# Cross-attention with an image branch: query reads one group earlier, the residual sum behind a wait, first rows normalised ahead of the maxima

## What was changed

- SyncE reads the next tile's queries back in group 1 instead of group 2, behind that group's transposes.
- GpSimd's sum of x and the bias also waits for the differences of the image scores (`diff_ready`) of its tile.
- The first two tiles of x are loaded ahead of the key weights, and squared (ScalarE) and normalised (GpSimd) ahead of the across-partition maxima, in scratch rows of their own. The maximum of the key weights is taken ahead of the context's factors.
- The second batch's tables are filled later: by ScalarE in the groups of tile 0, and by VectorE behind the first maxima. TensorE waits for them at the first tile of the second batch.

```diff
@@ early rows and their scratch
-            return x_junk if known(n) and n == 1 else x_hat
+            return early_rows[:, n] if before(n, 2) else x_hat
@@ SyncE, loads
+            load_x(0, 0)
+            load_x(1, 1)
             w_k_chunks = w_k.rearrange("(c p) n -> p c n", p=P)
             sp.dma_start(w_stage[:, 0, 0:EC // 2], ...).then_inc(ld_k_head, 16)
             sp.dma_start(w_stage[:, 0, EC // 2:EC], ...).then_inc(ld_k, 16)
-            load_x(0, 0)
-            load_x(1, 1)
@@ SyncE, loop
                     if g == 1 and not before(n, 2):
                         transpose_pip(n - 2)
-                    if g == 2 and queries_next:
+                    if g == 1 and queries_next:
                         stack_queries(n + 1, 1 - u)
@@ GpSimd
+            unit_rows(0, 0)
+            unit_rows(1, 1)
             across(0, N_CTX)
             across(1, N_WK)
             nc.gpsimd.memset(t_rest[:], 0.0).then_inc(zeroed, 1)
-            inputs_read(pool)
-            unit_rows(0, 0)
-            unit_rows(1, 1)
             across(2, N_WV)
...
             def residual(n, u):
                 pool.wait_ge(ld_res[u], (n - u + 2) * 8)
+                pool.wait_ge(diff_ready, n + 1)
                 nc.gpsimd.tensor_tensor(x_res[:, u, :], x_res[:, u, :], bias_sb[:], ALU.add
@@ ScalarE
+            for n in range(2):
+                row_squares(n, n)
             for k in range(len(jobs)):
...
-                if k == job_at("kT")[0]:
+                if k == job_at("v")[0]:
                     inputs_read(act)
-                    for n in range(2):
-                        row_squares(n, n)
...
-                    rest_values(0).then_inc(tables_ready, 1)
-                if k == job_at("wv")[0]:
-                    rest_values(1).then_inc(tables_ready, 1)
+                    rest_values(0, range(4)).then_inc(tables_ready, 1)
@@ ScalarE, loop
+                    if before(n, 1) and g < 4:
+                        rest_values(1, (g,)).then_inc(tables_ready, 1)
@@ VectorE
                 if kind == "kT":
+                    dve.wait_ge(ld_k_head, 16)
+                    dve.wait_ge(ld_k, 16)
+                    largest(N(M0 + N_WK), w_stage[:, 0].rearrange("p a n -> p (a n)")).then_inc(part_max, 1)
                     magnitude(N_CTX, 0, None, R_CTX)
...
-                    magnitude(N_WK, 1, w_stage[:, 0], R_WK)
+                    magnitude(N_WK, 1, None, R_WK)
...
+            def norm_tables(b):
+                for hl in range(2):
+                    last = nc.vector.tensor_copy(t_main[:, hl, b, :, D:W], ...)
+                    for q in range(4):
+                        last = nc.vector.tensor_copy(t_rest[rows, hl, b, :, q % 2, D:WR], ...)
+                return last
...
             maxima(0, 0, 0, 0)
+            norm_tables(1).then_inc(tables_ready, 1)
@@ TensorE
             for n, u, b, first_pair in tiles(pe):
+                if known(n) and n == TPB:
+                    pe.wait_ge(tables_ready, 7)
```

More of the change, by code:

```diff
@@ L165, in xattn_program @@
         q_hl = part(P, 2, CC * P, dt=F16)
-        x_spare = area[:, cut[0]:cut[0] + C]
         q_stack = part(P, 2, HG, NG * P, dt=F16)
@@ L305, in prepared @@
             eng.wait_ge(wsplit_lo, 2)
-            eng.wait_ge(tables_ready, 3)
+            eng.wait_ge(tables_ready, 2)
             eng.wait_ge(k_stacked, 16 * 4 * HG)
@@ L338, in residual_added @@
                 eng.wait_ge(y_ready[half], count)
+        early_rows = wv_hl[:].rearrange("p a b c -> p (a b c)").bitcast(F32).rearrange("p (n c) -> p n c", n=2)
+        early_junk = wo_hl[:].rearrange("p a k c -> p (a k c)").bitcast(F32)[:, 0:2 * C].rearrange(
+            "p (n c) -> p n c", n=2)
         def unit_row(n):
-            return x_junk if known(n) and n == 1 else x_hat
+            return early_rows[:, n] if before(n, 2) else x_hat
         def loads_ahead(n):
@@ L356, in _ @@
                 sp.dma_start(ctx_rest[b * 32:b * 32 + 32, :], ctx[b, 0:32, :]).then_inc(ld_ctx, 16)
-            w_k_chunks = w_k.rearrange("(c p) n -> p c n", p=P)
-            sp.dma_start(w_stage[:, 0, 0:EC // 2], w_k_chunks[:, 0:EC // 2]).then_inc(ld_k_head, 16)
-            sp.dma_start(w_stage[:, 0, EC // 2:EC], w_k_chunks[:, EC // 2:EC]).then_inc(ld_k, 16)
             def load_x(n, u):
@@ L364, in _ @@
             load_x(1, 1)
+            w_k_chunks = w_k.rearrange("(c p) n -> p c n", p=P)
+            sp.dma_start(w_stage[:, 0, 0:EC // 2], w_k_chunks[:, 0:EC // 2]).then_inc(ld_k_head, 16)
+            sp.dma_start(w_stage[:, 0, EC // 2:EC], w_k_chunks[:, EC // 2:EC]).then_inc(ld_k, 16)
             sp.dma_start(w_stage[:, 1], w_v.rearrange("(c p) n -> p c n", p=P)).then_inc(ld_v, 16)
@@ L704, in row_squares @@
                     act.wait_ge(xsq_guard, n)
-                nc.scalar.activation(x_spare if before(n, 2) and n else x_junk, x_in[:, u, :], ACT.Square, scale=X_UP ** -1, accum_out=x_sq[:, u:u + 1]
+                nc.scalar.activation(early_junk[:, n] if before(n, 2) else x_junk, x_in[:, u, :], ACT.Square, scale=X_UP ** -1, accum_out=x_sq[:, u:u + 1]
                                      ).then_inc(xsq_ready, 1)
@@ L724, in split_weight, with rest_values @@
                 copy(dst, src, F(f)).then_inc(wsplit_hi, 1)
-            def rest_values(b):
+            def rest_values(b, quarters):
                 for hl in range(2):
@@ L731, in rest_values @@
                         vr = v_rest[r, hl, :].rearrange("p (n h d) -> p n h d", h=2, d=D)
-                        for q in range(4):
+                        for q in quarters:
                             rows = slice(32 * q, 32 * q + TR)
@@ L736, in rest_values @@
                 return last
+            for n in range(2):
+                row_squares(n, n)
             for k in range(len(jobs)):
                 kind, who = jobs[k][0], jobs[k][3]
+                if k == job_at("v")[3]:
+                    act.wait_ge(xsq_ready, 2)
                 if k == job_at("v")[1]:
@@ L924, in factors @@
                     link(ts(F(GF), F(GF), 2.0 ** 4))
-                    dve.wait_ge(ld_k_head, 16)
-                    dve.wait_ge(ld_k, 16)
-                    magnitude(N_WK, 1, w_stage[:, 0], R_WK)
+                    magnitude(N_WK, 1, None, R_WK)
                     link(ts(F(KF), F(R_WK), F(R_CTX)))
@@ L963, in factors @@
                     ts(F(WVF), F(SCR0), F(R_WO)).then_inc(fac_ready, 1)
+            def norm_tables(b):
+                for hl in range(2):
+                    last = nc.vector.tensor_copy(t_main[:, hl, b, :, D:W],
+                                                 repeated(g_nat[:, hl, b:b + 1, 0:W - D], 1, HEADS))
+                    for q in range(4):
+                        rows, r = slice(32 * q, 32 * q + TR), slice(32 * b, 32 * b + TR)
+                        last = nc.vector.tensor_copy(
+                            t_rest[rows, hl, b, :, q % 2, D:WR],
+                            repeated(g_rest[r, hl:hl + 1, 0:WR - D], 1, NPR))
+                return last
             def row_factors(n, u):
@@ L1011, in _ @@
                     dve.wait_ge(zeroed, 6)
[L1012 to L1021, removed]
+                    norm_tables(0).then_inc(tables_ready, 1)
                 if who == "act":
```

## The computation

```python
q = heads(x @ W_q)
k_t, v_t = heads(text @ W_k), heads(text @ W_v)
probs_t = softmax(einsum('bhsd,bhtd->bhst', q, k_t) * D ** -0.5)
text_out = einsum('bhst,bhtd->bhsd', probs_t, v_t)
k_ip, v_ip = heads(ip @ W_k_ip), heads(ip @ W_v_ip)
scores_ip = einsum('bhsd,bhnd->bhsn', q, k_ip) * D ** -0.5
qsem = l2norm(einsum('bhst,bte->bhse', probs_t, text))
sem = einsum('bhse,bne->bhsn', qsem, l2norm(ip))
probs_ip = softmax(scores_ip + 0.5 * sem) * mask[:, None]
ip_out = einsum('bhsn,bhnd->bhsd', probs_ip, v_ip)
out = (text_out + ip_out) @ W_out + b_out + x
```

## The kernel as it stood

| | |
|---|---|
| median of 3 runs | 820.44 us (818.01 to 822.92) |
| profiled execution | 820.88 us, span 819.1 us |
| granted TensorE clock, mean | 0.971 of full speed |
| TensorE busy | 706.3 us (86%) |
| VectorE busy | 658.5 us (80%) |
| ScalarE busy | 584.2 us (71%) |
| GpSimd busy | 448.5 us (55%) |

### Profiler output for the unedited kernel

The page is one execution under the profiler, slowest core; times in us unless marked ns, Lnnn a source line. Parts: engine busy times, 40 slices in busy tenths (PEclk is TensorE's granted clock), DMA queues, the critical chain, the costliest instruction groups (busy, mean ns, idle before and its releaser), DMA issues.

```text
span 819.1 us, 24498 instructions
## 1 busy us (share of the span) xinstructions
PE 706.3 (86%) x7773; PEld 596.0 (73%) x7773; DVE 658.5 (80%) x2522; ACT 584.2 (71%) x1657; POOL 448.5 (55%) x506
## 2 busy tenths in 40 slices
PE   4995857788989899999899988998989998989785
PEld 3663737677878787878788877777878787878663
DVE  5555866788888888888888888888888888888872
ACT  1123747778878787888788887877878787878750
POOL 1310002666566666666666666666666666666553
PEclk9997879999999999999999999999999999999988
DMA  8565233565555665656566766655565665655421
GB/s 316 214 192 157 66 100 83 114 135 122 143 134 142 143 145 140 145 140 146 138 151 148 145 143 136 154 143 144 147 147 147 144 147 144 147 134 134 111 68 52
DMA packets 187938, 114.78 MB, mean 140 GB/s; under 512 B 149016, under 2 KB 165416, under 8 KB 187888
## 3 DMA queue, kind: packets, MB, share of 16 engines
q1 hardware_dynamic: 187888, 114.15, 56.5%
HBM read 57.38 MB, written 20.97 MB: 96 GB/s over the span
## 4 chain that ended last, share of the span: by engine, by line
PE 34%; DVE 16%; issue 11%; ACT 10%; DMA 6%; POOL 4%; SPq 4%; DVEq 1%; ACTq 0%; POOLq 0%
PE ps L1307 10%; PE ps L1334 9%; DVE area L1056 5%; ACT area L698 5%; ACT area L809 5%; PE ps L1352 4%; DMA area<-q_back 4%; PE ps L1295 4%; PE ps L1283 3%; DVE area L1036 3%; SPq L422 2%; PE ps L1343 2%; PE ps L1319 2%; SPq L411 2%; DMA xT<-x_hl 2%
## 5 line engine op out<-in xcount | busy, mean ns | idle before, releaser
L809 ACT ACTIVATE area<-ps,area,row_c 128x150 f32<-128x150 f32 x640 | 256.7, 487 | 1.2
L698 ACT ACTIVATE area<-ps 128x512 f16<-128x512 f32 (+4 forms) x400 | 171.3, 431 | 97.9 <-PE ps L1352 27.1
L1334 PE MATMUL ps<-t_main,area 128*128 128x187 f16 x1920 | 186.8, 246 | 6.4 <-ACT area L698 4.4
L593 POOL TENSOR_TENSOR area<-area 128x128 f16<-128x128 f32 x160 | 67.8, 424 | 226.0 <-ACT area L698 218.7
L1334 PEld LDWEIGHTS ps<-t_main,area 128*128 128x128 f16 x1920 | 160.2, 98 | 22.1 <-issue 16.2
L1056 DVE CUSTOM_DVE_ANT_0 area<-ps,area 128x150 f32<-128x150 f32 x640 | 161.2, 308 | 16.2 <-PE ps L1343 15.8
L1307 PE MATMUL ps<-wo_hl,area 128*128 128x320 f16 x960 | 154.5, 304 | 16.1 <-DVE area L877 8.3
L1283 PE MATMUL ps<-xT,wq_hl 128*128 128x128 f16 x2400 | 150.4, 224 | 14.8 <-DMA xT<-x_hl 14.8
L1036 DVE TENSOR_REDUCE area<-ps 128x4 f32<-128x600 f32 x160 | 124.6, 779 | 44.8 <-PE ps L1295 38.2
L1283 PEld LDWEIGHTS ps<-xT,wq_hl 128*128 128x128 f16 x2400 | 143.9, 100 | 16.3 <-issue 12.3
L1047 DVE TENSOR_TENSOR area<-ps,area 128x512 f16<-128x512 f32 x160 | 109.9, 687 | 26.2 <-ACT area L698 25.1
(11 more groups left out here) (105 smaller groups left out, 825.1 us busy)
## 6 DMA issues: line engine op xcount, KB each, us to landing
area<-q_back SPq DMA_DIRECT2D x128, 160.0 KB, 3.2
x_in<-in_x SPq DMA_DIRECT2D x32, 320.0 KB, 3.2
q_back<-area SPq DMA_DIRECT2D x32, 320.0 KB, 2.2
area<-in_x SPq DMA_DIRECT2D x32, 320.0 KB, 3.1
out<-area SPq DMA_DIRECT2D x32, 320.0 KB, 2.3
area<-area SPq DMA_TRANSPOSE x224, 2.3
area<-in_L_xattn_W_k SPq DMA_DIRECT2D x2, 1280.0 KB, 10.2
area<-in_L_xattn_W_v SPq DMA_DIRECT2D x1, 2560.0 KB, 17.7
```

What stands on the lines that cost most here:

```text
L698: return nc.scalar.activation(o, i, ACT.Copy, scale=scale)
L809: last = nc.scalar.activation(e[:, g, j, :], src, ACT.Exp, bias=s_bias[:, par, j // 2, j % 2:j % 2 + 1], scale=row_c[:, u:u + 1])
L1334: nc.tensor.matmul(ps[:, BANK_N + pr, hh * W:(hh + 1) * W], eT[:, par, e_part, j * P:(j + 1) * P], t_main[:, t_part, b, g * HG + j, :], st ...
```

## On the chip

Run time went down by 1.6%.

The changed kernel took 807.58 us (median of 4, 805.96 to 808.4) against 820.38 us before: ratio 0.9841, 95% interval 0.9807 to 0.9875, so about 13 us faster. The forecast was 798 us with a range of 782 to 813: right in direction and inside the range of 31 us, but of the 22 us counted only 13 came.

The account below looks back on a forecast made before the run. TensorE was taken to have little slack in the main loop (86% busy), most of it at tile boundaries. From 820.4 us, 17 (reads), 3 (residual sum) and 2 (start) were subtracted: 798 us, range 782 to 813.

Parts of the forecast that it names:

- the 22 us counted: Whole kernel: 17 us from the query reads, 3 from the residual sum's wait, 2 from the part before the loop.
- the reads: Tile boundary in the main loop: reads start about 2.5 us earlier, covering nearly all 27.0 us of TensorE's waits; 17 counted.
- the residual sum: Each tile: GpSimd's sum lengthens VectorE's difference, 13 us in 30 tiles; part of the delay moves on, 3 us counted.
- the discount from 27 to 17: Tile boundary: TensorE is 86% busy and next scores then wait for VectorE and ScalarE, so 17 of 27 us counted.
- The waits that would have made it slower: Each tile: group 2's transpose behind four reads delays value products about 1 us, nothing else won: about 850 us; slower 0.04.
- The start: Before the loop: table copies moved off the stretch ahead of the last query split, first rows loaded earlier; 2 us counted.
- the table copies: Before the loop: half of VectorE's copies leave the stretch, 3 us at most, some given back in the first tile.
- the earlier loads and normalising: Before the loop: first rows' loads ahead of the key weights cost about as much as their early normalising brings.

## Afterwards

### Why the prediction was right in direction and too high in size

The change made the kernel 13 us faster (807.6 against 820.4 us), and the main cause is in the loop, in two parts that the intervals do not tell apart in size. The wait that keeps GpSimd's sum of x and the bias off VectorE's image-score difference gives 6.4 us (3.9 to 9.0) when it is made alone, and reading the next tile's queries back one group earlier gives 5.0 us (3.2 to 6.8) alone. The rearranged start gives 2.2 us alone. Together that is 13.6 us, and 13.0 were measured. The forecast of 798 us came within 10 us of the measured time partly by luck: it had the reads 12 us too high and the residual sum 3.4 us too low, and the two errors lie in opposite directions.

**The reads: mechanism right, size wrong.** The prediction took TensorE's 27.0 us of waits for the read-back queries, expected the reads to start 2.5 us earlier, and counted 17 us as time. The reads did start 2.6 us earlier (at 382.37 instead of 384.94 us in one tile), and all 27.0 us did vanish, but the reads alone brought 5.0 us. The step that failed is the discount from 27 to 17: it rested on how busy TensorE was, instead of on what would have ended the wait next. At the step that issues the next tile's scores TensorE needs the queries, the exponentials of the group and then the float16 copy of the transposed exponentials. With the reads early it waited 18.5 instead of 9.0 us in total for the exponentials and 9.5 instead of 1.5 us for the copies, and all of its waits together fell from 49.4 to 45.3 us. In one tile where it had waited 0.59 us for the reads it then waited 0.35 and 0.31 us for ScalarE. In the kernel whose residual sum stands behind the last product the same reads removed 23.3 us of waits, 18.6 us came back as those two waits, and the time fell by 5.5 us, from 801.6 to 796.1. So 80 to 85% of the removed waits came back as waits for something else, most of them for ScalarE.

**The residual sum: mechanism right, worth underrated.** The prediction said that the sum holds the difference (13 us in 30 tiles) and that with the new wait part of the delay moves to the scaling by the mask and the last product. It did, to the scaling alone: the difference fell from 686 to 242 ns and the scaling rose from 327 to 628 ns, while the last product stayed at 242 ns. The 13 us were right as a sum, but they were ten tiles of 1.33 us each. The prediction counted 3 us of time, and 6.4 were measured. What was mis-sized is how much of the delay goes and what it is worth in time. VectorE's small operations at the end of a tile are followed at once by the maxima of the next group, so a held one delays the whole tile: with the sum cut to one column VectorE's busy time fell by 16.9 us and the kernel by 16.5 us; with the sum behind the last product VectorE's fell by 11.0 us and the kernel by 11.5 us; with the change's own wait alone VectorE's fell by 5.3 us and the kernel by 6.4 us. The rate is close to one. That the cause is the overlap, and not the 43 us of work that GpSimd loses with the sum cut to one column, shows in a kernel with the sum whole and behind the last product: it took 14.5 us less than the same kernel with the sum in its old place (801.6 against 816.1 us). The difference is besides what ScalarE's next operation in program order waits for: that wait fell from 31.3 to 16.2 us with the new wait alone.

**How the one engine holds the other.** Beside GpSimd's sum of 128x640 float32, a difference begun at 394.31 us ended only at 395.88, just after the sum (394.24 to 395.77). A few hundredths of a microsecond decide it: the ten differences begun 0.06 to 0.07 us after the sum took 1.57 to 1.58 us, and the 18 begun 0.02 to 0.11 us before it took 0.24 us. In the changed kernel the scaling of 128x20 elements begun at 385.43 ended at 386.06, just after the sum (to 386.03). A `TENSOR_REDUCE` in the same stretch kept its 0.23 us, and so did the maxima, read from PSUM, their 0.78 us when the sum was moved beside them. The Trainium skill, in the page "SBUF — State Buffer", section "Who interferes with whom", states that VectorE shares one pair of SBUF ports with GpSimd, that a VectorE operation with two SBUF inputs (against a GpSimd operation that reads SBUF) or in a mode that uses two ports contends for it, and that the loser "fully blocks". The difference with its two SBUF inputs, the two reductions that ran free and the ends that coincide with the end of the sum fit; there the traces agree. The scaling has one tile as input and fits only if it ran in such a mode, which no trace shows.

**The waits that would have made it slower did not come.** The way to a slower kernel that the prediction gave was that group 2's transposes, now queued behind the four reads, would hold up the value products by about 1 us a tile (850 us). In the changed kernel TensorE's products with `t_rest`, which need those transposed tiles, show no wait on them, and the transposes' time from issue to landing has a median of 2.3 us in both kernels. The waits of the output product on DMA are 4.3 us in 6 times, 3.2 us more than the 1.1 us before.

**The start: the number right, partly by luck.** Two us were predicted and 2.2 measured, with an interval from 0.3 to 4.2. The prediction allowed 3 us at most from the table copies, nothing from the earlier loads and normalising, and some given back in the first tile. The first scores start 5.7 us earlier when the start alone is changed, about twice what it allowed. In the first tile about 2 us are given back: from the first scores to VectorE's product for the image weights it is 49.1 us in the mean of the four traces with the new start and 47.2 us in the four with the old. VectorE and ScalarE fill the second batch's tables there (5.4 us of ScalarE's copies), which is the likely reason; it is not shown. How much each of the moved pieces brings was not tried.

**What the change left.** It put the sum behind the difference, where it holds the scaling in every tile. With the sum behind the last product instead, the kernel took 796.1 us, 11.5 us less than the changed one.

### What to carry to other kernels

Before counting a removed wait as time, look at the step in which it stands and list what else that step needs: the gain is the distance to the next releaser, and it was about a fifth of the wait here (5.0 of 27.0 us). An operation whose duration differs from that of its twins in the same profile (1.57 us against 0.24) is being held by something; find what runs beside it to the same end, and put that behind the last operation that can be held, not behind the first. Look at the single operations and not at the mean: here a mean of 0.69 us was ten times 1.57 and twenty times 0.24. On a stretch that the next group's work follows at once, what one small operation of a tile loses, the kernel loses nearly in full: here 16.5 us of time for 16.9 us of VectorE.

### What the runs showed of the hardware

- One GpSimd `tensor_tensor` on 128x640 float32 (1.54 us) held a VectorE `TENSOR_TENSOR` on 128x80 from SBUF for up to 1.33 us (1.57 against 0.24), and a `TENSOR_SCALAR` on 128x20 for 0.38 us on average (628 against 246 ns). GpSimd's own operation was not lengthened in the changed kernel (1.53 to 1.55 us over all 32 tiles); in the kernel before it took up to 1.62 us where the difference had begun 0.02 to 0.05 us ahead of it.
- Which of the two began first decided: a `TENSOR_TENSOR` on 128x80 begun 0.02 to 0.11 us before the sum took 0.24 us (18 times), one begun 0.06 to 0.07 us after it took 1.57 to 1.58 us (10 times).
- Not held beside it: a `RECIPROCAL` on 128x20 (0.28 us), a `TENSOR_REDUCE` on 128x80 (0.23 us), a `TENSOR_REDUCE` from PSUM (0.78 us), a `TENSOR_SCALAR` on 128x6 (0.22 us) and a `TENSOR_TENSOR` on 128x512 with one input in PSUM (0.68 us).
